# Expert routing block by block instead of two blocks at once, in a fused vision-transformer kernel

## The edit

- The routing works on one block (4 groups of 98 tokens) at a time, so each of its operations has half the width and is issued twice as often. The exponentials and the final weights have two buffers, the rest one.
- VectorE's order: norm 0, norm 1, groups of block 0, norm 2, experts of block 0, norm 3; the routing of the other three blocks stands between the shared pair's steps.
- The low parts of the shared pair's hidden products move from GpSimd to VectorE.
- The routing weights are turned, kept and stored per block, in four steps instead of two.
- GpSimd makes the first sums of rows after its low part of block 2 instead of before it, and the second beside the weights' low parts; ScalarE's high parts of these sums move with them.

```diff
-GE = 2 * GROUPS * EXPERTS
-GG = 2 * GROUPS * ROUTE_GROUPS
+GE = GROUPS * EXPERTS
+GG = GROUPS * ROUTE_GROUPS
...
-            store_comb(0)
-            sp.wait_ge(s_og_used, CH * BLOCKS)
-            sp.wait_ge(s_stored, 16)
-            load_comb(1, 0)
-            load_comb(1, 1)
...
+            sp.wait_ge(s_og_used, CH * BLOCKS)
             load_sums(1, 1)
+            for b in range(2):
+                store_comb(b)
+                sp.wait_ge(s_stored, 16 * (b + 1))
+                load_comb(1, b)
...
-            def turn_comb(i):
-
-                pe.wait_ge(s_comb_done, i + 1)
+            def turn_comb(b):
+
+                pe.wait_ge(s_comb_done, b + 1)
+                if b >= 1:
+                    pe.wait_ge(s_comb_kept, b)
...
-                    def turn_second_half():
+                    def turn_then_shared():
+                        pe.wait_ge(s_added, 2)
+                        turn_comb(2)
+                        pe.wait_ge(s_comb_kept, 3)
+                        shared_down(BLOCKS - 1)
+
+                    def turn_last():
                         pe.wait_ge(s_added, BLOCKS)
-                        turn_comb(1)
+                        turn_comb(3)
...
-                    half_pair(p, 0, w, [lambda: shared_down(BLOCKS - 1), turn_second_half], first=True)
+                    half_pair(p, 0, w, [turn_then_shared, turn_last], first=True)
...
             turn_comb(0)
             shared_up(2)
+            turn_comb(1)
             pe.wait_ge(s_exp_done, BLOCKS)
-            pe.wait_ge(s_comb_kept, 1)
+            pe.wait_ge(s_comb_kept, 2)
             shared_down(1)
...
             norm(0)
-            for b in range(1, BLOCKS):
-                norm(b)
-                if b == BLOCKS - 2:
-                    route_groups(0)
+            norm(1)
+            route_groups(0)
+            norm(2)
+            route_experts(0)
+            norm(3)
...
+            def shared_low(b):
+                low_parts(b, b % 2, hidden[0])
+
             shared_hidden(0)
-            route_experts(0)
+            shared_low(0)
+            route_groups(1)
+            route_experts(1)
             shared_hidden(1)
+            shared_low(1)
+            route_groups(2)
+            shared_hidden(2)
+            shared_low(2)
             dve.wait_ge(s_acc_set, 2 * BLOCKS)
             add_shared(0)
-            shared_hidden(2)
+            route_experts(2)
             add_shared(1)
-            route_groups(1)
             shared_hidden(3)
+            shared_low(3)
             add_shared(2)
-            route_experts(1)
+            route_groups(3)
+            route_experts(3)
             pair_units(1, 1, first=True)
...
-            def keep_comb(i):
-                act.wait_ge(s_comb_turned, i + 1)
-                if i >= 1:
-                    act.wait_ge(s_stored, 16 * i)
-                act.activation(comb_sb, bank[7][0:2 * EXPERTS, 0:BT], ACT.Copy).then_inc(s_comb_kept, 1)
+            def keep_comb(b):
+                act.wait_ge(s_comb_turned, b + 1)
+                if b >= 1:
+                    act.wait_ge(s_stored, 16 * b)
+                act.activation(comb_sb, bank[7][0:EXPERTS, 0:BT], ACT.Copy).then_inc(s_comb_kept, 1)
...
-                if b == BLOCKS - 2:
-                    sums_high(0)
...
             copy_x3(BLOCKS - 1)
+            sums_high(0)
             split_ups(0, 0)
...
-                if b == BLOCKS - 2:
-                    add_sums(0)
-                    sums_low(0)
                 experts_input(b)
...
-            for b in range(BLOCKS):
-                for e in range(2):
-                    pool.wait_ge(s_hid_hi, 2 * b + e + 1)
-                    pool.tensor_tensor(hid_at(b % 2, e, 1), hidden[0][e], hid_at(b % 2, e, 0).bitcast(F32),
-                                       ALU.subtract).then_inc(s_hid_lo, 1)
-                if b == 0:
-                    experts_input(BLOCKS - 1)
-                if b == 1:
-                    add_sums(1)
-                    split_low(G0, 1, 0, 1, s_wsplit_lo)
-                if b == 2:
-                    split_low(G1, 2, 2, 2, s_wsplit_lo)
-                    split_low(DOWN, 2, 4, 3, s_dsplit_lo)
-                if b == 3:
-                    sums_low(1)
+            add_sums(0)
+            sums_low(0)
+            experts_input(BLOCKS - 1)
+            split_low(G0, 1, 0, 1, s_wsplit_lo)
+            split_low(G1, 2, 2, 2, s_wsplit_lo)
+            add_sums(1)
+            split_low(DOWN, 2, 4, 3, s_dsplit_lo)
+            sums_low(1)
```

More of the change, by code:

```diff
@@ L81 @@
 CHUNK_COLS = MATS * KD * P
-GE = 2 * GROUPS * EXPERTS
-GG = 2 * GROUPS * ROUTE_GROUPS
+GE = GROUPS * EXPERTS
+GG = GROUPS * ROUTE_GROUPS
+ROUTE_STEPS = 20
 PB, PLOGIT, PTOKB, PBO, PGAMMA, PBETA, PCOLS = 0, 32, 40, 42, 44, 46, 48
@@ L122, in build @@
         small = sb("small", 96)
-        rt = sb("router", 7 * GE + 9 * GG + 4 * GROUPS)
+        rt = sb("router", 14 * GE + 18 * GG + 4 * GROUPS)
         def cut(t, at, n):
@@ L155, in build @@
         comb_sb, at = cut(work, at, BT)
-        comb_sb = comb_sb[0:2 * EXPERTS, :]
+        comb_sb = comb_sb[0:EXPERTS, :]
         at = CH * TOKENS // 2
@@ L242, in rview @@
             return rt[0:GT, at:at + n]
-        r_exp, r_score, r_choice, r_a, r_b, r_c, comb_tok = (rview(i * GE, GE) for i in range(7))
-        r_max, r_min = rview(7 * GE, 2 * GG), rview(7 * GE + 2 * GG, 2 * GG)
-        r_gs, r_t0, r_t1, r_gtop, r_top = (rview(7 * GE + (4 + i) * GG, GG) for i in range(5))
+        r_exp, comb_tok = [[rview((2 * i + k) * GE, GE) for k in range(2)] for i in range(2)]
+        r_score, r_choice, r_a, r_b, r_c = (rview((4 + i) * GE, GE) for i in range(5))
+        r_max, r_min = rview(9 * GE, 2 * GG), rview(9 * GE + 2 * GG, 2 * GG)
+        r_gs, r_t0, r_t1, r_gtop, r_top = (rview(9 * GE + (4 + i) * GG, GG) for i in range(5))
         r_sel = r_t1
-        r_sum = rview(7 * GE + 9 * GG, 2 * GROUPS)
-        r_inv = rview(7 * GE + 9 * GG + 2 * GROUPS, 2 * GROUPS)
+        r_sum = rview(9 * GE + 9 * GG, GROUPS)
+        r_inv = rview(9 * GE + 9 * GG + GROUPS, GROUPS)
         stat = small[0:GT, 0:GROUPS * 6].rearrange("p (g n) -> p g n", g=GROUPS)
@@ L456, in _, with store_comb @@
                 sp.dma_start(raw[:, p * PAIR_COLS:(p + 1) * PAIR_COLS], w_ffn[p]).then_inc(s_pair_in[p], 16)
-            def store_comb(i):
-                sp.wait_ge(s_comb_kept, i + 1)
-                sp.dma_start(comb_rows[2 * i * EXPERTS:2 * (i + 1) * EXPERTS, :], comb_sb).then_inc(s_stored, 16)
+            def store_comb(b):
+                sp.wait_ge(s_comb_kept, b + 1)
+                sp.dma_start(comb_rows[b * EXPERTS:(b + 1) * EXPERTS, :], comb_sb).then_inc(s_stored, 16)
             def load_comb(pair, b):
@@ L496, in comb_ahead @@
                     load_comb(p + (b + 2) // BLOCKS, (b + 2) % BLOCKS)
-            store_comb(1)
-            sp.wait_ge(s_stored, 16 * 2)
             def pair_ahead(p, w):
                 comb_ahead(p, range(1))
-                if isinstance(p, int) and p == 1:
-                    sp.wait_ge(s_y_ready, BLOCKS)
                 load_sums(p + 1, 1 - w)
@@ L508, in pair_ahead @@
                 comb_ahead(p, range(2, BLOCKS))
-            pair_ahead(1, 1)
+            store_comb(2)
+            sp.wait_ge(s_stored, 16 * 3)
+            comb_ahead(1, range(1))
+            store_comb(3)
+            sp.wait_ge(s_stored, 16 * 4)
+            comb_ahead(1, range(1, 2))
+            sp.wait_ge(s_y_ready, BLOCKS)
+            load_sums(2, 0)
+            load_weights(1, 1)
+            comb_ahead(1, range(2, BLOCKS))
             pair_ahead(2, 0)
@@ L774, in route @@
                 mm.then_inc(s_logits, 1)
-            def turn_comb(i):
-                pe.wait_ge(s_comb_done, i + 1)
+            def turn_comb(b):
+                pe.wait_ge(s_comb_done, b + 1)
+                if b >= 1:
+                    pe.wait_ge(s_comb_kept, b)
                 for g in range(GROUPS):
-                    mm = pe.transpose(bank[7][0:2 * EXPERTS, g * GT:(g + 1) * GT],
-                                      comb_tok[:, 2 * g * EXPERTS:2 * (g + 1) * EXPERTS], ident[0:GT, 0:GT])
+                    mm = pe.transpose(bank[7][0:EXPERTS, g * GT:(g + 1) * GT],
+                                      comb_tok[b % 2][:, g * EXPERTS:(g + 1) * EXPERTS], ident[0:GT, 0:GT])
                 mm.then_inc(s_comb_turned, 1)
@@ L905, in pair_products @@
                 if first:
-                    def turn_second_half():
+                    def turn_then_shared():
[4 more added lines that the diff above has]
+                    def turn_last():
                         pe.wait_ge(s_added, BLOCKS)
-                        turn_comb(1)
+                        turn_comb(3)
                     def down_after_turn():
-                        pe.wait_ge(s_comb_kept, 2)
+                        pe.wait_ge(s_comb_kept, BLOCKS)
                         expert_down(p, 0, w)
```

(38 more changed lines are left out.)

## The computation

```python
scores = jax.nn.sigmoid(h @ gate_w.T)                       # 32 experts
sc = scores + gate_bias
grp = sc.reshape(-1, 8, 4)                                  # 8 groups of 4
group_scores = jax.lax.top_k(grp, 2)[0].sum(-1)
gidx = jax.lax.top_k(group_scores, 4)[1]                    # 4 groups stay
smask = ...                                                 # mask of their experts
masked = jnp.where(smask > 0, sc, 0)
tki = jax.lax.top_k(masked, 8)[1]                           # 8 experts stay
tkw = jnp.take_along_axis(scores, tki, axis=1)
tkw = tkw / (tkw.sum(-1, keepdims=True) + 1e-20) * 2.5
combine = (jax.nn.one_hot(tki, 32) * tkw[..., None]).sum(1)
g = silu(einsum('th,eih->tei', h, w_gate)); u = einsum('th,eih->tei', h, w_up)
routed = einsum('tei,ehi->th', g * u * combine[:, :, None], w_down)
shared = silu(h @ sh_gate.T) * (h @ sh_up.T) @ sh_down.T
```

## The kernel as it stood

| | before |
|---|---|
| time, median of 3 runs | 771.7 us (770.47 to 773.51) |
| time of the profiled execution | 771.74 us |
| its span | 769.9 us |
| TensorE busy | 734.8 us (95%) |
| VectorE busy | 565.7 us (73%) |
| ScalarE busy | 363.8 us (47%) |
| GpSimd busy | 368.5 us (48%) |
| TensorE in the chain that ended last | 86% of the span |
| VectorE in that chain | 9% of the span |

### One profiled run, no edit

One profiled execution on the slowest core, in us unless ns is written; L12 is line 12 of the kernel. 1 busy time (PEld: TensorE's weight loads), 2 busy tenths in 40 slices (PEclk: granted clock), 3 DMA queues, 4 the chain that ended last, 5 costly groups with the idle time before them and its releaser, 6 DMA issues.

```text
span 769.9 us, 17418 instructions
## 1 busy us (share of the span) xinstructions
PE 734.8 (95%) x5768; PEld 716.1 (93%) x5768; DVE 565.7 (73%) x1405; ACT 363.8 (47%) x769; POOL 368.5 (48%) x340
## 2 busy tenths in 40 slices
PE   6878999999999999989899999999999999999996
PEld 6867999999999998988799999999999999999995
DVE  5886778777777772387977877877778678777775
ACT  5555222222222224867355556456565565564551
POOL 5564999538538407774634333333433333333332
PEclk9999999999999999999899999999999999999999
DMA  7400556243242301000335334444344443344332
GB/s 262 176 1 28 202 190 235 114 164 136 73 145 107 114 30 42 1 1 13 91 138 184 121 116 166 160 161 137 107 150 177 159 157 109 123 168 158 122 80 84
DMA packets 43578, 94.39 MB, mean 123 GB/s; under 512 B 4624, under 2 KB 21904, under 8 KB 43536
## 3 DMA queue, kind: packets, MB, share of 16 engines
q1 hardware_dynamic: 43536, 93.85, 35.5%
HBM read 75.25 MB, written 18.58 MB: 122 GB/s over the span
## 4 chain that ended last, share of the span: by engine, by line
PE 86%; DVE 9%; issue 2%; ACT 1%; POOL 1%; DMA 1%; SPq 0%; DVEq 0%; ACTq 0%
PE bank L531 15%; PE bank L533 14%; PE bank L532 14%; PE bank L863 10%; PE bank L865 10%; PE bank L864 10%; PE bank L635 4%; PE bank L663 3%; PE bank L640 3%; PE bank L622 2%; DVE moving_parts L953 1%; DMA gated_heads<-in_w_tok 1%; PE bank L564 1%; DVE work L1257 1%; DVE small L1045 1%
## 5 line engine op out<-in xcount | busy, mean ns | idle before, releaser
L1860 POOL TENSOR_TENSOR gated_heads<-gated_heads,weights_tok_out 128x392 f32<-128x392 f32 x128 | 129.5, 1031 | 244.3 <-ACT gated_heads L1645 200.3
L1283 DVE TENSOR_TENSOR token_store<-bank,token_store 128x392 f32<-128x392 f32 x136 | 70.2, 557 | 86.0 <-PE bank L533 86.0
L1645 ACT ACTIVATE gated_heads<-bank 128x392 f32<-128x392 f32 x128 | 61.0, 512 | 104.0 <-PE bank L865 103.2
L531 PE MATMUL bank<-moving_parts,weights_tok_out 128*128 128x392 f32 x240 | 85.1, 355 | 12.2 <-DVE moving_parts L953 7.3
L1464 ACT ACTIVATE work<-bank,small 128x392 f32<-128x392 f32 x32 | 18.8, 588 | 123.5 <-DVE gated_heads L1136 123.5
L531 PE MATMUL bank<-xn_hi,weights_even 128*128 128x392 f32 x160 | 58.8, 368 | 5.5 <-DVE work L1240 2.9
L531 PEld LDWEIGHTS bank<-moving_parts,weights_tok_out 128*128 128x128 f32 x240 | 46.2, 192 | 14.4 <-issue 10.9
L532 PE MATMUL bank<-xn_hi,weights_even 128*128 128x392 f32 x160 | 55.1, 344 | 0.0
L533 PE MATMUL bank<-xn_lo,weights_even 128*128 128x392 f32 x160 | 54.8, 342 | 0.0
L1613 ACT ACTIVATE bank<-bank 128x392 f32<-128x392 f32 x64 | 29.7, 481 | 41.8 <-PE bank L865 41.5
L533 PE MATMUL bank<-moving_parts,weights_even 128*128 128x392 f32 x144 | 49.2, 341 | 0.0
(11 more groups left out here) (228 smaller groups left out, 2351.2 us busy)
## 6 DMA issues: line engine op xcount, KB each, us to landing
weights_tok_out<-comb_dram SPq DMA_DIRECT2D x128, 196.0 KB, 3.5
weights_raw<-in_w_ffn SPq DMA_DIRECT2D x17, 768.0 KB, 6.1
weights_raw<-in_w_qkvg SPq DMA_DIRECT2D x8, 512.0 KB, 4.7
sum_in_even<-in_w_ffn SPq DMA_DIRECT2D x8, 512.0 KB, 4.3
weights_raw<-in_w_ffn SPq DMA_DIRECT2D x8, 512.0 KB, 4.1
operand_sums<-sum_in_even SPq DMA_DIRECT2D x8, 512.0 KB, 2.9
operand_sums<-sum_out_even SPq DMA_DIRECT2D x8, 512.0 KB, 2.6
operand_sums<-weights_raw SPq DMA_DIRECT2D x8, 512.0 KB, 4.2
```

Source lines behind the costliest of these rows:

```text
L531: pe.matmul(dst, wl, xh, start=first, stop=False)
L1283: ins = dve.tensor_tensor(acc(b, m), bank[first_bank + m][:, 0:BT], acc(b, m), ALU.add)
L1645: act.activation(silu_g[t][e], bank[e if t == 0 else 2 + e][:, 0:BT], ACT.Silu).then_inc(s_silu_done, 1)
L1860: pool.tensor_tensor(weighted[t][e], silu_g[t][e], comb[t][:, e * BT:(e + 1) * BT], ALU.mult).then_inc(s_weighted_done, 1)
```

## Measured

New time over old: 1.0094, so slower.

The changed kernel takes 779.0 us (median of 6 runs, 777.86 to 780.06) against 771.3 us of the kernel before in the same comparison: the ratio is 1.0094, with a 95% interval of 1.0079 to 1.0110. It is slower by about 7.7 us, where 4.5 us less was forecast.

What follows compares the result with a forecast made beforehand. TensorE is nearly gapless, so time can be won only where it waits, here on VectorE. 2.9 + 2.5 + 3 = 8.4 us at stake, some 4 given back, about 4.5 kept: 767.2 us, range 761.0 to 773.0.

Steps and rivals of the forecast that it cites:

- TensorE waits for VectorE, and only there can time be won: Around the change, nearly gapless TensorE waits twice on VectorE: 2.9 us for the fourth norm, 2.5 us for the fourth shared hidden product.
- Group choice in the pause before norm 2 lets norm 3 start some 4 us earlier, and the 2.9 us wait goes: Block 0's group choice fills VectorE's pause; only one block's expert choice precedes norm 3, ending TensorE's 2.9 us fourth-norm wait.
- A block's group choice costs a little over half of the 9.6 us of two blocks, and some 4 us in all are given back: On VectorE, narrower routing means more instructions; of 8.4 us at stake, some 4 are lost again, about 4.5 kept.
- One small step of the kernel before: In VectorE's double routing ahead of norm 3, the prediction noted one small operation taking 1.75 us instead of 0.23.
- TensorE may wait a microsecond or two for the second hidden product: Block 1's routing now stands before the second shared hidden product on VectorE, so TensorE may wait there 1 or 2 us.
- The place ahead of the hidden product: Follow-up theory: routing's place before the second hidden product makes the 9.4 us wait; product first would give 770 to 773 us.
- The clock comes back, 3 us: In the 8 us behind TensorE's 2.5 us wait, granted clock was 0.54 and 0.60, an estimated 3 us to win.
- Each block's turned weights wait for a store: In the per-block routing, each block's transposed weights also wait for a store; no size of its own was given.
- Low parts on VectorE cost 4 us: VectorE takes the eight low parts from GpSimd, 8 x 0.5 us = 4 us.
- The strongest way to the other side: VectorE's longer list, beside GpSimd's sums, delays hidden products; TensorE waits longer at a lower clock: about 776 us; slower 0.11.

## Looking back

### Why the prediction was wrong

The main cause: behind the last norm, VectorE's list of work up to the first sums of the routed pair grew from 36.8 to 47.8 us, more than its earlier start of 2.6 us could pay, and TensorE waits for that list. The sums came 8.4 us later (396.42 against 388.05, where 384 to 386 was forecast), of which 7.1 us were left in the span. The list grew for two reasons. With the row sums and most low parts that GpSimd makes there turned into fills that read nothing, in both kernels, it still grew by 6.7 us, and the time by 4.3 us (770.6 against 766.3): in these traces VectorE is busy with routing for 5.3 us more and with the low parts for 4.2 us, and pauses for about 2.5 us less. The rest of the loss, about 3 us (8.4 us gained by the fills in the changed kernel less 5.4 us in the kernel before), is that VectorE's small steps stand still beside GpSimd. That they do so more often because there are more of them is argued, not measured by itself.

Point by point:

- *TensorE waits for VectorE, and only there can time be won.* Right, and it decided the other way.
- *Group choice in the pause before norm 2 lets norm 3 start some 4 us earlier, and the 2.9 us wait goes.* Right: norm 3 started at 341.54 instead of 346.00, and that wait is gone. Unseen was that the group choice of block 0 takes 9.5 us, so norm 2 starts 5.6 us later (333.15 against 327.56) and TensorE waits 1.0 us for it.
- *A block's group choice costs a little over half of the 9.6 us of two blocks, and some 4 us in all are given back.* This is the step that failed: behind the last norm VectorE's list grew by about 11 us, not by 4. A group choice took 13.3 us for block 1 and 9.5 us for block 0 with GpSimd busy, and 5.2 us for block 2 and 5.6 us for block 3 with GpSimd nearly idle, so the half was right only without company. The 9.6 us were themselves a matter of place: most small steps of the two blocks ran in GpSimd's pauses, from 339.4 to 340.6 us and from 342.5 to 353.1. One small step of the kernel before, 1.75 us instead of 0.23, was the sign of it: GpSimd's low part of block 2 ran from 340.62 to 342.53, and that step ended with it. Company is the smaller part of the miss. The 4 us are what the low parts alone come to; the group choice of block 1, which stood ahead of norm 3 and now stands behind it, costs about 5 us even without company, and has no term in the sum.
- *TensorE may wait a microsecond or two for the second hidden product.* It waited 9.4 us, since the whole routing of block 1 took 16.6 us ahead of it. With GpSimd held back until that routing was over, it took 8.2 us and the wait was 1.0 us.
- *The place ahead of the hidden product.* Taking the product first left the time at 780.3 us: the wait went to the next thing that the routing makes, 7.7 us at the turn of its weights.
- *The clock comes back, 3 us.* It did not: there was still a long wait, and behind it the granted clock was 0.50 from 368 to 372 us and 0.74 from 372 to 376.
- *Each block's turned weights wait for a store.* TensorE waited 1.1 us for ScalarE to keep the weights of block 2, a wait that the kernel before does not have. It ends ahead of the first sums, and no run took it out.
- *Low parts on VectorE cost 4 us.* Their busy time was 5.2 us, and 4.2 with the fills. Given back to GpSimd, they shortened VectorE's list by 2.9 us. The time does not show it: 778.8 us, with an interval of the ratio that overlaps the changed kernel's. In that run's trace the last stretch, which the change does not touch, ran at a lower clock and took 2.6 us longer.
- *The strongest way to the other side* was named rightly (a longer list with GpSimd's sums beside it, a longer wait, a slower clock, 776 us), and given too small a chance; the time was 3 us beyond it.

Half width saves little here. With the fills in place of GpSimd's sums and low parts, the routing of block 1 takes 8.3 us, and that of two blocks at once 7.2 us for the groups and 5.5 us for the experts, 12.7 us; two blocks one by one cost 16.6 us. A 98x64 step takes 0.22 us and a 98x32 step 0.19 us.

That VectorE's small steps stand still beside GpSimd agrees with the Trainium skill. Its page "SBUF — State Buffer", section "Who interferes with whom", says that a VectorE instruction with two inputs in SBUF contends with a GpSimd instruction that reads SBUF, not with one that only writes it, and calls the pair of ports that the two engines share an exclusive lock. The trace agrees: steps of 98x32 took 1.07 and 1.91 us beside GpSimd's subtractions and 0.19 us beside its fills, and the reciprocal, which has one input, did not change (953 to 954 ns).

Open: what the narrower steps and the low parts each cost in time was not measured. The fills are also shorter than what they replace (0.4 us instead of 1.0), so part of the fills' gains may be results that are ready earlier. And TensorE's clock near the end lengthens some traces by 1.6 to 2.6 us: those of both kernels with fills have it (14.3 and 13.3 us from the last long wait to the end), the ones of the kernels before and after do not (11.7 us in both). How many of the executions behind each median have it is not known, so the 4.3 and 3 us are rough; counted from norm 0, which runs ahead of all that changes, to the first sums, the delay is 8.1 us, of which 5.2 stay with the fills in both kernels and 2.8 go.

### What to carry to other kernels

Before splitting work on VectorE into smaller pieces to fit a pause, count the instructions that read two operands in SBUF and look at what GpSimd does in the place where they will run: each may last as long as GpSimd's instruction beside it, whatever its own size. Count also what moves behind the last point that the work used to stand ahead of. Removing one wait of TensorE is worth nothing while the list of the engine that it waits for ends at the same time; measure that list from end to end, and line traces up at an instruction ahead of the change (here they were apart by up to 3.3 us). A duration measured in one place of a program holds for another place only if the neighbour engine is as quiet there.

### What the runs showed of the hardware

- GpSimd's work cost VectorE the same in the two places tried: the three routings behind norm 3 summed to 34.0 us with GpSimd working beside block 1, and to 34.0 us with it held back until block 1 was done.
- One-operand operations of VectorE with a scalar were held up too: L1230 (98x128) took 0.23 us for block 2 and 0.92 us for block 1 while GpSimd added row sums.
- With the same two waits of 2.0 and 1.2 us near the end, TensorE kept a granted clock of 1.00 in the traces of the kernels before and after (11.7 us from the first of them to the end), and fell to 0.50, its level of 1.2 GHz, behind the first of them in four other traces (13.3 to 14.3 us).
